# A two-pass mixture of experts around attention: the last three row tiles of the second pass go to the sums through one-hot products

### Which function is being tuned?

```python
x = x + 0.5 * ffn(layernorm(x))      # x: 8 x 256 x 128, so 2048 tokens of 128
x = x + attn(layernorm(x))           # differential attention, 8 heads
x = x + 0.5 * ffn(layernorm(x))      # the same weights again

def ffn(x):                          # 8 experts, top 2, width 512
    p = softmax(x @ Wr + br); probs, idx = top_k(p, 2); probs /= probs.sum(-1)
    h = layernorm(relu(x @ W1[e] + b1[e])) * g1[e] + be1[e]
    y = layernorm(relu(h @ W2[e] + b2[e])) * g2[e] + be2[e]
    return sum over the token's 2 experts of prob * y
```

### What was edited?

Of the 39 tiles of the second loop the first 36 are scattered as before, to a region of `y_scratch` that is filled with zeros during the first loop. The rows of tiles 36 to 38 are not scattered. Their numbers are read back from the sorted array, GpSimd turns them into token numbers and gate entries, GpSimd and VectorE (`token_part`) build three one-hot matrices of 128 x 2048, and the gate of each row, gathered from DRAM, is multiplied into the row's scale. TensorE then adds one-hot times rows into the shared-bias banks (`last_products`, 48 products of 128 x 128), where 35 warming products stood. The order of the last additions and stores changes as well.

```diff
@@ moe_sync, second pass
-            sp.wait_ge(S["yst0"], 16 * PAIRS)
-            sp.wait_ge(S["yst1"], 16 * (SLOT_TILES - PAIRS))
+            sp.wait_ge(sems["f1"]["gsum"], 2)
+            sp.dma_start(gate_dram.rearrange("(p a) o -> p (a o)", p=P), gate_rows).then_inc(s_ld_x, 16)
+            sp.wait_ge(S["yst0"], 16 * LATE)
+            sp.wait_ge(S["yst1"], 16 * LATE)
@@ moe_sync, first pass, and load_tiles
+                    if p in (4, 8):
+                        zero_rows(sp, p // 4 - 1)
...
+                if n == a + 3 and q == 1:
+                    for c in range(LATE_TILES):
+                        sp.dma_start(late_rows_end[:, c, :], xr_dram[bass.ds(where(2 * LATE + c), P), DIM - 1:ROW]).then_inc(s_ld_w1, 16)
+        def zero_rows(sp, h):
+            zeros = row_buf[1][:].rearrange("p (c w) -> p c w", w=ROW)[:, 0:TT, 0:DIM]
+            sp.dma_start(y_dram[YROWS:YROWS + TOPK * TOK, :].rearrange("(p a) d -> p a d", p=P)[:, TT * h:TT * h + TT, :], zeros
+                         ).then_inc(sems["f1"]["xnst"], 16)
@@ moe_gpsimd, second pass
-                for p in range(2, PAIRS):
+                late = sems["f1"]["oh"]
+                def late_numbers():
+                    pool.wait_ge(s_ld_w1, 16 + 16 * LATE_TILES)
+                    pool.tensor_scalar(late_entry, late_number, -float(YROWS), float(TOPK * TOK - 1), ALU.add, ALU.min).then_inc(late, 1)
+                    pool.tensor_scalar(late_token, late_number, -float(YROWS) - 0.5, 0.5, ALU.add, ALU.mult).then_inc(late, 1)
+                    for n, whole in ((8, WHOLE), (9, -WHOLE)):
+                        pool.wait_ge(late, n)
+                        pool.tensor_scalar(late_token, late_token, whole, None, ALU.add).then_inc(late, 1)
+                    pool.wait_ge(A["st"], BATCH * HEADS)
+                    pool.iota(tokens.rearrange("p (t e) -> p t e", e=P), pattern=[[1, TT], [TT, P]], base=0, channel_multiplier=0,
+                              allow_small_or_imprecise_dtypes=True).then_inc(late, 1)
+                    pool.wait_ge(late, 11)
+                def late_part(j):
+                    n, a = j // 8, j % 8 * (TT * P // 8)
+                    last = pool.tensor_scalar(token_oh[n][:, a:a + TT * P // 8], tokens[:, a:a + TT * P // 8], late_token[:, n:n + 1], None, ALU.is_equal)
...
+                part = 0
+                for p in range(2, LATE):
                     outgoing(p)
-                    if p + 4 < PAIRS:
+                    if p + 4 < LATE:
                         numbers(p + 4)
                     if p == 4:
                         pool.wait_ge(S["top"], 1)
                         pool.tensor_tensor(gden[:], euler[:], mw[:], ALU.pow).then_inc(S["gexp"], 1)
+                        late_numbers()
+                    if 5 <= p < LATE - 1:
+                        for j in range(2 if p in (6, 8, 10, 12) else 1):
+                            late_part(part)
+                            part += 1
+                    if p == 14:
+                        late_gates()
@@ moe_tensor
-                keep_warm(35, 6)
+                last_products(pe, S)
                 combine_tensor(pe, S)
...
+        LAST_ORDER = (0, 2, 1, 3)
+        def last_products(pe, S):
+            pe.wait_ge(sems["f1"]["oh"], 6 + 6 + PAIRS // 2 - 2 - AHEAD // 2)
+            for p in range(LATE, PAIRS):
+                pe.wait_ge(S["yf"], p + 1)
+                for q in LAST_ORDER:
+                    for t in range(4):
+                        for j in range(min(2, SLOT_TILES - 2 * p)):
+                            a = (4 * q + t) * P
+                            last = pe.matmul(bank[BE2_BANKS[q]][:, t * DIM:(t + 1) * DIM], token_oh[2 * (p - LATE) + j][:, a:a + P], yo[:, p % 2, j, :],
+                                             start=False, stop=(p == PAIRS - 1), skip_group_check=True)
+                    if p == PAIRS - 1 and q in LAST_ORDER[0:2]:
+                        last.then_inc(S["be2"], 1)
@@ VectorE: y_norm, the loop, and the end
+                if S is sems["f2"] and isinstance(m, int) and m >= LATE:
+                    dve.wait_ge(s_brb, 16 + 16 * LATE_TILES)
+                    ls.settle()
+                    c = 2 * (m - LATE)
+                    dve.tensor_tensor(r2[:, u, 0:k], r2[:, u, 0:k], late_gate[:, c:c + k], ALU.mult)
...
+        def token_part(dve, i):
+            w = TT * P // 4
+            a = (i & 3) * w
+            dve.wait_ge(sems["f1"]["oh"], 11)
+            dve.tensor_scalar(token_oh[2][:, bass.ds(a, w)], tokens[:, bass.ds(a, w)], late_token[:, 2:3], None, ALU.is_equal
+                              ).then_inc(sems["f1"]["oh"], 1)
...
             with dve.Fori(1 if first else AHEAD // 2, PAIRS // 2 - 2) as i:
                 e = experts(dve, eid, i * 4 - 2, 4)
                 for u in range(2):
                     body(i * 2 + u, u, e[2 * u:2 * u + 2])
+                if not first:
+                    token_part(dve, i)
...
-            for q in (1, 2, 3, 0) if first else (0, 2):
+            for q in (1, 2, 3, 0) if first else ():
...
             weigh_rows(0, 0)
             weigh_rows(1, 4)
-            weigh_rows(4, 8)
-            add_products(2, 3, 2)
-            weigh_rows(5, 13)
-            add_products(6, 7, 4)
+            add_shared(0, 8, 5)
+            weigh_rows(4, 9)
+            add_products(2, 3, S["pcomb"], 2)
+            weigh_rows(5, 14)
+            add_shared(4, 18, 6)
+            add_products(6, 7, S["pcomb"], 4)
```

More of the change, by code:

```diff
@@ L45 @@
 ROW = DIM + 1
+YROWS = (SLOT_TILES + 1) * P
+WHOLE = 2.0 ** 23
 LATE = PAIRS - 2
@@ L121, in build @@
         xn_dram = nc.dram_tensor("xn_scratch", [TOK, DIM], F32).ap()
-        y_dram = nc.dram_tensor("y_scratch", [YBASE + TOPK * TOK + 40 * P, DIM], F32).ap()
+        y_dram = nc.dram_tensor("y_scratch", [YROWS + TOPK * TOK + 40 * P, DIM], F32).ap()
+        gate_dram = nc.dram_tensor("gate_scratch", [TOPK * TOK, 1], F32).ap()
         xr_dram = nc.dram_tensor("xr_scratch", [NE * TOK + (NE - 1) * P, ROW], F32).ap()
@@ L313, in build @@
         first_at_row = early[:, 2696:2696 + TOPK * 2].bitcast(U32)
+        late_rows_end = slot_t[:, 0:2 * LATE_TILES].rearrange("p (n w) -> p n w", w=2)
+        late_number, late_token, late_gate = late_rows_end[:, :, 1], slot_t[:, 8:8 + LATE_TILES], slot_t[:, 16:16 + LATE_TILES]
+        late_entry = slot_i[:, 0:LATE_TILES]
+        gate_rows = tcol[:]
+        tokens = wide16[:].bitcast(F32)
+        token_oh = [yk4[:].rearrange("p a k d -> p (a k d)"), row_buf[0][:, 0:TT * P], row_buf[1][:, 0:TT * P]]
         names = {"f1": "xnst oh slotp", "f2": "base pos sc"}
@@ L326, in build @@
         ROWS = 16 * 2 * TOPK
-        EMPTIED = 16 + 16 * (NE + 1)
+        EMPTIED = 16 + 16 * (NE + 3)
         def landed(b):
@@ L361, in moe_sync @@
                 load_tiles(sp, S, q)
-            sp.wait_ge(S["yst0"], 16 * PAIRS)
-            sp.wait_ge(S["yst1"], 16 * (SLOT_TILES - PAIRS))
-            rows_y = y_dram[YBASE:YBASE + TOPK * TOK, :].rearrange("(p a) d -> p a d", p=P)
+            sp.wait_ge(sems["f1"]["gsum"], 2)
+            sp.dma_start(gate_dram.rearrange("(p a) o -> p (a o)", p=P), gate_rows).then_inc(s_ld_x, 16)
+            sp.wait_ge(S["yst0"], 16 * LATE)
+            sp.wait_ge(S["yst1"], 16 * LATE)
+            rows_y = y_dram[YROWS:YROWS + TOPK * TOK, :].rearrange("(p a) d -> p a d", p=P)
             for b in LOAD_ORDER:
@@ L416, in row_numbers @@
         def row_numbers(pool, half):
-            return pool.iota(rows_of[half][:, :, :, DIM], pattern=[[TOPK, HALF], [1, TOPK]], base=YBASE + TOPK * HALF * half,
+            return pool.iota(rows_of[half][:, :, :, DIM], pattern=[[TOPK, HALF], [1, TOPK]], base=YROWS + TOPK * HALF * half,
                              channel_multiplier=TOPK * TT, allow_small_or_imprecise_dtypes=True)
@@ L470, in moe_gpsimd, with late_gates @@
                 outgoing(1)
-                for p in range(2, PAIRS):
+                late = sems["f1"]["oh"]
[13 more added lines that the diff above has]
+                    last = pool.tensor_scalar(token_oh[n][:, a:a + TT * P // 8], tokens[:, a:a + TT * P // 8], late_token[:, n:n + 1], None, ALU.is_equal)
+                    if j == 15:
+                        last.then_inc(late, 1)
+                def late_gates():
+                    pool.wait_ge(s_ld_x, 32)
+                    for c in range(LATE_TILES):
+                        pool.indirect_dma_start(out=late_gate[:, c:c + 1], out_offset=None, in_=gate_dram,
+                                                in_offset=bass.IndirectOffsetOnAxis(ap=late_entry[:, c:c + 1], axis=0)
+                                                ).then_inc(s_brb, 16)
+                part = 0
+                for p in range(2, LATE):
                     outgoing(p)
-                    if p + 4 < PAIRS:
+                    if p + 4 < LATE:
                         numbers(p + 4)
@@ L477, in moe_gpsimd @@
```

(31 more changed lines are left out.)

### What does the profiler show before the change?

One profiled execution on the slowest core, in us unless ns is written; L12 is line 12 of the kernel. 1 busy time (PEld: TensorE's weight loads), 2 busy tenths in 40 slices (PEclk: granted clock), 3 DMA queues, 4 the chain that ended last, 5 costly groups with the idle time before them and its releaser, 6 DMA issues.

```text
span 466.3 us, 11961 instructions
## 1 busy us (share of the span) xinstructions
PE 415.0 (89%) x3697; PEld 285.8 (61%) x3704; DVE 351.0 (75%) x1291; ACT 290.2 (62%) x591; POOL 255.3 (55%) x355
## 2 busy tenths in 40 slices
PE   7999999999999887889989889877699799998994
PEld 7635577777768444456555656654387677776643
DVE  5865677777788668778898898877378877877855
ACT  1277786766765355787777778765456467665640
POOL 8783544334381556663857658567516766554340
PEclk9888999999999999999999999999799899999999
DMA  7910025444434110100000000011211212211017
GB/s 209 330 81 19 28 61 207 169 148 141 140 131 155 47 34 25 30 13 14 18 19 26 24 24 24 26 41 30 70 31 46 68 49 61 57 51 46 25 58 243
DMA packets 26001, 35.18 MB, mean 75 GB/s; under 512 B 4297, under 2 KB 18689, under 8 KB 24802
## 3 DMA queue, kind: packets, MB, share of 16 engines
q1 hardware_dynamic: 21010, 24.68, 16.1%
q0 software_dynamic: 4944, 9.90, 7.4%
HBM read 15.45 MB, written 18.30 MB: 72 GB/s over the span
## 4 chain that ended last, share of the span: by engine, by line
PE 32%; DVE 25%; issue 12%; ACT 11%; DMA 9%; POOL 6%; DVEq 3%; SPq 1%; POOLq 0%; ACTq 0%
ACT wide L691 7%; DVE st L1183 5%; PE bank L841 4%; DVE mx L1916 4%; DVE yy L1200 3%; PE bank L859 3%; DMA yk<-y_scratch,posi 3%; DVE st L1208 2%; PE bank L2112 2%; POOL yk L1350 2%; DVE yy L1206 2%; PE bank L1628 2%; DMA early<-y_scratch 2%; PE bank L1762 2%; PE bank L1689 2%
## 5 line engine op out<-in xcount | busy, mean ns | idle before, releaser
L859 PEld LDWEIGHTS bank<-w2c,hT 128*128 128x128 f32 x624 | 75.4, 194 | 26.2 <-issue 25.9
L859 PE MATMUL bank<-w2c,hT 128*128 x624 | 78.3, 279 | 6.3 <-ACT hT L697 3.6
L841 PE MATMUL bank<-w1s,xT 128*128 x156 | 75.8, 608 | 1.7 <-ACT xT L684 0.7
L484 POOL DMA_INDIRECT xgw<-xn_scratch,slot_u x39 | 37.1, 952 | 55.5 <-PE bank L830 43.2
L1916 DVE TENSOR_REDUCE mx<-bank 128x4 f32<-128x1024 f32 (+1 forms) x48 | 58.4, 1220 | 9.9 <-PE bank L1659 9.9
L1475 ACT ACTIVATE early<-bank 128x768 f32<-128x768 f32 x64 | 51.9, 815 | 20.8 <-PE bank L1679 20.2
L455 POOL DMA_INDIRECT y_scratch<-yo,dest_u x39 | 39.3, 1007 | 37.4 <-ACT yo L712 30.0
L1183 DVE BATCH_NORM_STATS2 st<-wide 128x6 f32<-128x512 f32 x78 | 50.1, 683 | 7.3 <-ACT wide L691 6.1
L697 ACT COPY hT<-bank 128x1024 f32<-128x1024 f32 (+1 forms) x40 | 39.6, 989 | 20.0 <-PE bank L850 20.0
L850 PE MATMUL bank<-ident,wide 128*128 128x128 f32 x312 | 41.8, 276 | 4.9 <-ACT wide L691 4.7
L433 POOL DMA_INDIRECT xr_scratch<-row_buf,hi_i x32 | 32.3, 1008 | 22.8 <-DVE hi_i L644 9.4
(11 more groups left out here) (360 smaller groups left out, 913.4 us busy)
## 6 DMA issues: line engine op xcount, KB each, us to landing
xr_scratch<-row_buf SPq DMA_DIRECT2D x8, 1032.0 KB
xgw<-xr_scratch SPq DMA_DIRECT2D x39, 64.5 KB, 1.8
y_scratch<-yo SPq DMA_DIRECT2D x19, 128.0 KB, 1.8
w1s<-in_L_ffn_W_dram SPq DMA_DIRECT2D x1, 2048.0 KB, 10.5
early<-y_scratch SPq DMA_DIRECT2D x8, 256.0 KB, 3.7
xn_scratch<-row_buf SPq DMA_DIRECT2D x1, 1024.0 KB
out_dram<-xs SPq DMA_DIRECT2D x8, 128.0 KB, 2.3
row_buf<-row_buf SPq DMA_DIRECT2D x6, 128.0 KB
```

The costliest lines, as they stand in the source:

```text
L484: pool.indirect_dma_start(out=xg[:, u, :], out_offset=None, in_=xn_dram, in_offset=bass.IndirectOffsetOnAxis(ap=slot_u[:, n:n + 1], axis=0 ...
L841: last = pe.matmul(bank[h_at[u] + j][:], xT[:, u, j, :], w1s[:, bass.ds(e * FF, FF)], start=True, stop=True)
L859: last = pe.matmul(bank[7][:, j * DIM:(j + 1) * DIM], hT[:, u, j, c * P:(c + 1) * P], w2c[:, bass.ds(e * (FC * DIM) + c * DIM, DIM)], star ...
```

### What were the times without the change?

| | |
|---|---|
| three runs | 466.86, 461.96, 466.47 us; median 466.47 |
| profiled execution | 468.08 us, its span 466.3 us, granted clock 0.978 |
| TensorE (PE) | busy 415.0 us, 89% |
| VectorE (DVE) | busy 351.0 us, 75% |
| ScalarE (ACT) | busy 290.2 us, 62% |
| GpSimd (POOL) | busy 255.3 us, 55% |

### What was expected?

Bounds: the VectorE-ScalarE chain in the second expert loop, and the wait for the last tile's rows in the tail. Sum: 466.5 - 3.1 + 1.6 + 0.7 + 0.4 = 466.1; predicted 465.7 us, range 461.5 to 469.5.

### What happened to the run time?

Change in run time: +1.4%.

The changed kernel took 472.61 us (median of 10 runs, 470.15 to 473.53); the kernel before took 466.67 us beside it (10 runs, 461.96 to 468.07). The medians differ by 5.9 us. The ratio taken from all runs is 1.0137, 95% interval 1.010 to 1.0175: slower by 1.4%, outside the range forecast.

The account below looks back on a forecast made before the run.

Parts of the forecast that it names:

- the price of the products: Tail, TensorE: 48 more products at 0.145 us each, 7.0 us, run ahead of the 32 diagonal products (4.6 us).
- GpSimd's one-hot pieces: Second expert loop: sixteen pieces at about 1.1 us each nearly fill GpSimd's free time; no cost in the sum.
- The loads start 5.3 us earlier: Tail: loads need only the scatters up to tile 35, so they start near 447.1 us instead of 452.38.
- the tail gains 3.1: Tail: diagonal products end near 459.3 us, after the loads, and the program ends at about 463.2, 3.1 us gained.
- VectorE's pieces: Second loop: five 512-column pieces of the third one-hot, about 0.45 us each on the chain, cost 1.0 to 2.2 us.
- GpSimd's number work: Second loop: about 3.2 us ahead of the scatter at 384.98; VectorE's wait and the late scatter cost about 0.7 us.
- The gate steps and the zero stores: Gate steps and the first loop's zero stores: together they add about 0.4 us.
- The way to slower that was named: Second loop: GpSimd falls behind 0.6 us per pair with two pieces, ScalarE waits for its output buffer; 471 us.

### Why was the prediction wrong?

The main cause of the slowdown of 5.9 us: the earlier loads were worth 5 us in the tail, and two pieces of new work, which lie on the path one after the other, cost more. The one-hot products kept TensorE busy for 10.7 us ahead of the diagonal products; with them left out the kernel took 468.2 us instead of 472.6. The preparation of the one-hots in the loop delayed the pairs behind it; with it left out the kernel took 467.9 us. With both left out it took 462.7 us, 3.9 us below the kernel before. Two steps of the prediction failed: the price of the products (7.0 us, measured 10.7), and GpSimd's one-hot pieces, for which no cost stood in the sum (measured 2.2 us). The rest of the loop's cost came out near the forecast in sum.

1. **The loads start 5.3 us earlier: right.** Forecast near 447.1 us, the trace has 446.85, and without products and loop work the tail was 5.0 us shorter than before, the new order of the last additions and stores included.

2. **The products take 7.0 us and the diagonal products 4.6, so the tail gains 3.1: wrong, the term was mis-sized.** That TensorE's products would end last instead of the loads was right. Their price was read from the trace before as eight products in 1.16 us. It was eight matmul records, of four float32 products: a batch of two tiles and two experts is four, and every float32 product leaves two records. The forecast counted the diagonal products in records (32) and the one-hot products by the code (48), at one price for both. The chain of the changed kernel shows 96 records for the 48 products, in 10.72 us, so 0.22 us each; then 32 records for 16 diagonal products, 3.74 us. From 447.52 to 461.81 that is 14.3 us where 11.6 were forecast. What follows the last product took 4.6 us where 3.9 were forecast, and the products began 0.5 us sooner, measured from the last tile's output. The tail from that output to the end went from 17.70 to 17.55 us: 0.15 gained, not 3.1.

3. **VectorE's pieces cost the loop 1.6 us and GpSimd's number work 0.7: near in sum, not in its parts.** With all this work left out the kernel took 467.9 us, with the number work put back alone 469.7, with VectorE's pieces and their wait too 470.4: 1.8 and 0.6 us, the second not clear of noise. The forecast knew that GpSimd is behind at the scatter of pair 5 (at 384.98 us in the kernel before, behind a power operation of 2.9 us) and named two that wait there: VectorE for the numbers, and ScalarE for the output buffer that this scatter frees. A third was missing: SyncE wants the row numbers of pair 9, which GpSimd works out behind that scatter, before it loads pair 11. The waits stand side by side, so taking one away gains little. With VectorE's wait put one iteration later the kernel took 473.1 us, no less: ScalarE then waited 0.9 us for the scatter and TensorE 1.25 and 0.8 us for the load. With the number work kept and nobody waiting for its result, TensorE waited 1.5 us for that load, and behind the wait it ran at half its clock (0.50 from 393 to 396 us).

4. **GpSimd's sixteen pieces nearly fill its free time: right. That this costs nothing: wrong.** Each took 0.94 us (1.1 forecast), and in the loop from pair 8 on GpSimd waited only 1.5 us for ScalarE's rows, where it had waited 14.9. Leaving the pieces out alone gave 470.4 us, 2.2 less. For 1.0 us of it the trace shows how: from pair 9 to pair 17 VectorE, which is on the chain, took 0.98 us longer for four instructions that ran beside GpSimd's work. The largest, on 256 columns, normally 0.29 us, took 0.81 at 390.50, beside a double piece of GpSimd. The Trainium skill, "GPSIMD Engine Reference", section 1 (Specifications), says that the two engines share SBUF interfaces and contend when VectorE runs in a two-port mode or reads two SBUF inputs; the trace agrees that they contend, with 0.81 against 0.29 us, and no run here shows which of the two conditions held. The rest of the 2.2 us stays open.

5. **The gate steps and the zero stores cost 0.4 us: too small.** The zero stores cost nothing in the first loop (96.03 us against 96.09). Scaling the last rows by gathered gates cost 0.28 us in each of the last two pairs, and the copy of the gates took 0.3 us. With products and loop work left out, 1.2 us more than before remained between the ReLU of pair 8 (ScalarE's, one per pair) and the output of the last tile.

6. **The way to slower that was named, 471 us, is near the 472.6 measured, but not by its reason.** GpSimd did fall behind, but in the loop of the changed kernel no wait of ScalarE for its output buffer shows, which the forecast named as the price. The number doesn't follow from its own terms either: 0.6 us in four pairs is 2.4, and the sum of 466.1 with it is 468.5. The products' true price was in neither. The 465.7 us given in the end lie 0.4 below the forecast's own sum, without a reason; that changes nothing here.

### What carries over to other kernels?

Before a duration is multiplied, count by the code how many operations stand behind an "x8" in the trace: a float32 product left two records here, and 48 products counted at the price of 48 records came to 7.0 us where they took 10.7. Work put on an engine because it is idle on average must be held against every wait on that engine at that place, buffers and addresses as well as data: taking away one wait gave nothing, since others stood beside it. And moving the start of a transfer earlier is worth only what the engines behind it can follow; here TensorE got 10.7 us of new work in the very gap that was to be closed.

### What did the runs show of the hardware that was not expected?

VectorE's `tensor_scalar` of 128x256 float32 took 0.29 us alone and up to 0.81 us beside GpSimd's `tensor_scalar` of 128x256, which itself took 0.93 to 1.22 us. VectorE's 512-column pieces took 0.47 us in all five cases without GpSimd's pieces, and 0.67 once with them, beside GpSimd's row-number work. Either engine can be the one that pays: a little later VectorE's piece kept its 0.47 us, and GpSimd's took 1.22 instead of 0.94. Timeline of the changed kernel:

```profile
394.60 0.67 DVE L1324 TENSOR_SCALAR row_buf<-wide,slot_t  x1
394.63 0.78 POOL L470 TENSOR_SCALAR dest_u<-xgw,slot_f 128x1 uint32<-128x1 f32 x2
...
404.39 1.22 POOL L512 TENSOR_SCALAR yk<-wide,slot_t 128x256 f32<-128x256 f32 x1
...
404.90 0.47 DVE L1324 TENSOR_SCALAR row_buf<-wide,slot_t  x1
```

TensorE's granted clock changed the span of one kernel by several us between executions: two windows of 5 us at 0.50, where the other execution had 1.00, put the kernel before 5.4 us behind by pair 6 of the second loop, nearly as much as the change itself cost. It can fall inside the stretch that is measured: with only the number work of the loop kept, TensorE waited 1.5 and 0.75 us for two loads, the clock of the 3 us behind them was 0.50 (1.2 GHz), and the same four matmul records took 3.58 us instead of 1.88. A wait of 1.25 and 0.83 us at the same place in another run left it at 1.00.
